# Column attention: GpSimd adds three of four chunks for the denominators, VectorE makes the lower part of the keys

### What is the reference?

```python
# d = 256 is split in 8 heads of 32; m = n = 512
qh = q.reshape(b * h, d // h, m)
kh = k.reshape(b * h, d // h, -1)
vh = v.reshape(b * h, c // h, -1)
scale = 1.0 / jnp.sqrt(jnp.asarray(d // h, dtype=q.dtype))
qk = jnp.einsum('bdm,bdn->bmn', qh, kh) * scale
sm = jax.nn.softmax(qk, axis=-1)
ret = jnp.einsum('bmn,bcn->bcm', sm, vh)
...
x = x + jnp.tanh(g_xattn[0]) * _L0_xattn_ref(_layernorm(x, axis=-1), ctx_2048, ctx_2048)
```

### Which lines change?

GpSimd also adds chunk 2 to the sum of chunks 0 and 1 (`add_third`), in its order between `residual(t - 2)` and `q_lo(t + 3)`. TensorE's product of ones with chunk 2 goes; chunk 3 starts the accumulation and the sums end it. `k_lo`, the subtraction that gives the lower part of the keys, moves from GpSimd to VectorE, in the loop after the reduction of pair 6 (`FIRST + 2`).

```diff
-    DENS = 3
+    DENS = 2
@@ block.gpsimd
-            def k_lo(t):
-                if t >= TILES:
-                    return
-                pool.wait_ge(k_hi_ready, t + 1)
-                nc.gpsimd.tensor_tensor(k_nat[:, t % 2, 1, :], ctx_nat[:, t % 3, :], k_nat[:, t % 2, 0, :],
-                                        ALU.subtract).then_inc(k_lo_ready, 1)
...
+            def add_third(t):
+                for h in every:
+                    pool.wait_ge(ring_read, item(t, 2, h) + 1)
+                    pool.wait_ge(summed, 2 * HEADS * t + h + 1)
+                    nc.gpsimd.tensor_tensor(sums[:, h, :], sums[:, h, :],
+                                            probs[:, (NT * t + 2) % CHUNKS, h, :], ALU.add).then_inc(summed, 1)
...
             for t in range(TILES):
-                k_lo(t + 3)
                 add_chunks(t)
                 residual(t - 2)
+                add_third(t)
                 q_lo(t + 3)
@@ block.scalar, exps
-                    if old % NT < 2:
-                        act.wait_ge(summed, HEADS * (old // NT) + h + 1)
+                    if old % NT < 3:
+                        act.wait_ge(summed, 2 * HEADS * (old // NT) + (HEADS if old % NT == 2 else 0) + h + 1)
                     elif h == 0:
-                        act.wait_ge(den_done, DENS * (old // NT) + old % NT - 1)
+                        act.wait_ge(den_done, DENS * (old // NT) + 1)
@@ block.vector
+            def k_lo(t):
+                if t >= TILES:
+                    return
+                dve.wait_ge(k_hi_ready, t + 1)
+                nc.vector.tensor_tensor(k_nat[:, t % 2, 1, :], ctx_nat[:, t % 3, :], k_nat[:, t % 2, 0, :],
+                                        ALU.subtract).then_inc(k_lo_ready, 1)
...
                     maximum(NT * HEADS * (t + 1) + AHEAD + i)
+                    if i == FIRST + 2:
+                        k_lo(t + 3)
@@ block.tensor
-                if k == 2:
-                    wait(pe, den_out, t)
+                wait(pe, den_out, t)
                 for h in range(HEADS):
                     mm = nc.tensor.matmul(ps_od[1][rows_of(h), :], c["ones"][:, 0:ROWS],
-                                          probs[:, (NT * t + k) % CHUNKS, h, :], start=(k == 2), stop=False)
+                                          probs[:, (NT * t + k) % CHUNKS, h, :], start=True, stop=False)
...
-                pe.wait_ge(summed, HEADS * t + HEADS)
+                pe.wait_ge(summed, 2 * HEADS * (t + 1))
...
                 numerator(t, 2)
-                denominator(t, 2)
```

More of the change, by code:

```diff
@@ L382, in _ @@
             pool.wait_ge(preset, 1)
-            k_lo(0)
             q_lo(0)
             stack_q(nc.gpsimd, 0)
-            k_lo(1)
             q_lo(1)
             stack_q(nc.gpsimd, 1)
-            k_lo(2)
             q_lo(2)
             for t in range(TILES):
-                k_lo(t + 3)
                 add_chunks(t)
                 residual(t - 2)
+                add_third(t)
                 q_lo(t + 3)
@@ L613, in strip_reciprocal @@
                 nc.vector.reciprocal(recip_strip[:], strip[:]).then_inc(strip_done, 1)
+            k_lo(0)
             for part in range(2):
+                if part == 1:
+                    k_lo(1)
                 for t in range(0 if part == 0 else 1, 1 if part == 0 else QUAD):
@@ L621, in _ @@
                 negated_mean(part)
+            k_lo(2)
             for n in range(HEADS * NT + AHEAD):
```

### Where does the old version spend its time?

The page is one execution under the profiler, slowest core; times in us unless marked ns, Lnnn a source line. Parts: engine busy times, 40 slices in busy tenths (PEclk is TensorE's granted clock), DMA queues, the critical chain, the costliest instruction groups (busy, mean ns, idle before and its releaser), DMA issues. The chain is left out here.

```text
span 1907.8 us, 28625 instructions
## 1 busy us (share of the span) xinstructions
PE 1753.1 (92%) x9576; PEld 1293.2 (68%) x9576; DVE 1227.5 (64%) x2504; ACT 810.8 (43%) x1484; POOL 730.0 (38%) x512
## 2 busy tenths in 40 slices
PE   5999999999996999999999427999999999999996
PEld 2555555555445888888887326888888878888885
DVE  6776677676547787787787465675555555555543
ACT  2777777777663343443442202323333323333331
POOL 6466655656551121121121103343434443535342
PEclk9999999999998999999999657999999999999998
DMA  6556656665512122212212302233444343424241
GB/s 172 155 152 169 155 152 167 159 165 143 158 53 86 59 69 75 77 63 76 80 59 74 132 0 89 89 117 106 136 119 130 101 122 99 127 94 127 94 110 23
DMA packets 137805, 206.73 MB, mean 108 GB/s; under 512 B 40408, under 2 KB 40408, under 8 KB 137696
## 3 DMA queue, kind: packets, MB, share of 16 engines
q1 hardware_dynamic: 108944, 161.82, 28.1%
q0 software_dynamic: 7808, 18.36, 4.7%
q10 hardware_dynamic: 20944, 25.14, 4.6%
HBM read 120.61 MB, written 33.80 MB: 81 GB/s over the span
## 5 line engine op out<-in xcount | busy, mean ns | idle before, releaser
L571 DVE TENSOR_REDUCE maxima<-ps_s 128x1 fp32r<-128x512 f32 x512 | 321.3, 680 | 153.8 <-PE ps_s L667 152.8
L1683 POOL TENSOR_TENSOR w_lo<-w_raw,w_hi 128x512 fp32r<-128x512 f32 x128 | 221.5, 1731 | 423.7 <-ACT w_hi L1676 407.5
L447 ACT ACTIVATE probs<-ps_st 128x512 f32<-128x512 f32 x512 | 270.5, 601 | 75.0 <-PE ps_st L675 72.3
L1841 ACT ACTIVATE hidden<-ps_h 128x512 f32<-128x512 f32 x128 | 76.6, 599 | 457.9 <-PE ps_h L1964 457.9
L667 PE MATMUL ps_s<-k_stack,q_stack 96*128 96x512 f32 x512 | 247.7, 490 | 18.3 <-DMA q_stack<-q_nat 8.9
L1891 DVE CAST hidden_hi<-hidden 128x512 fp32r<-128x512 f32 x128 | 56.8, 444 | 300.2 <-ACT hidden L1841 151.1
L667 PEld LDWEIGHTS ps_s<-k_stack,q_stack 96*128 96x128 f32 x512 | 158.4, 310 | 114.5 <-DVE maxima L571 52.5
L675 PE MATMUL ps_st<-q_stack,k_stack 97*128 97x512 f32 x512 | 208.5, 410 | 10.1 <-ACT probs L447 8.8
L1690 DVE TENSOR_TENSOR w_lo<-w_raw,w_hi 128x512 fp32r<-128x512 f32 x128 | 214.8, 1679 | 0.0
L1964 PE MATMUL ps_h<-rows_t_hi,w_hi 128*128 128x512 f32 x512 | 205.5, 401 | 2.1 <-DVE rows_t_lo L1869 1.4
L1964 PE MATMUL ps_h<-rows_t_lo,w_hi 128*128 128x512 f32 x512 | 203.1, 397 | 0.0
(11 more groups left out here) (254 smaller groups left out, 3387.5 us busy)
## 6 DMA issues: line engine op xcount, KB each, us to landing
w_raw<-in_L_ffn_W SPq DMA_DIRECT2D x64, 1024.0 KB, 7.3
k_stack<-k_nat SPq DMA_DIRECT2D x128, 128.0 KB, 2.8
q_stack<-q_nat SPq DMA_DIRECT2D x120, 128.0 KB, 2.6
ctx_nat<-in_ctx SPq DMA_DIRECT2D x32, 256.0 KB, 3.7
k_stack<-k_nat SPq DMA_DIRECT2D x128, 64.0 KB, 3.2
memt_d<-v_nat SPq DMA_DIRECT2D x32, 256.0 KB, 2.4
raw_up<-memt_d SPq DMA_DIRECT2D x16, 512.0 KB, 3.5
mem_raw<-in_ctx SPq DMA_DIRECT2D x16, 512.0 KB, 5.3
```

The lines of the kernel that those rows point to most:

```text
L447: nc.scalar.activation(probs[:, (NT * t + k) % CHUNKS, h, :], ps_st[n % RING][:], ACT.Exp, scale=SCALE).then_inc(ring_read, 1)
L571: nc.vector.tensor_reduce(maxima[:, h, j:j + 1], ps_s[n % RING][:], AX, ALU.max).then_inc(reduced, 1)
L1683: self.nc.gpsimd.tensor_tensor(self.w1[1][:, r], self.raw(t)[0], self.w1[0][:, r], ALU.subtract).then_inc(self.w1_lo_done, 1)
L1841: nc.scalar.activation(hidden[:, t % 2, :], ps_h[:, t % 2, :], ACT.Gelu).then_inc(gelu_done, 1)
```

### How fast was the old version?

| | |
|---|---|
| time, median of 3 runs | 1914.4 us (1909.14 to 1915.56) |
| the profiled execution | 1909.58 us, span 1907.8 us |
| busy in the span: TensorE, VectorE, ScalarE, GpSimd | 92%, 64%, 43%, 38% |
| busy from 200 to 300 us, inside the column attention | TensorE 97.06, VectorE 70.28, ScalarE 72.78, GpSimd 61.02 us |
| reductions of a 128x512 score tile in that stretch (16 a tile) | 98, mean 681 ns |
| transfers' share of the 16 engines in that stretch | 0.61 |
| a VectorE subtraction 128x512 into fp32r, later in the kernel | mean 726 ns |
| granted clock of TensorE in that stretch | 1.00 |

### What happened to the run time?

The kernel now needs 3.3% more time.

| | before | after |
|---|---|---|
| time, median of 4 runs | 1914.98 us | 1976.14 us (1970.04 to 1981.08) |
| ratio after to before | | 1.0327, 95% interval 1.0303 to 1.0350 |
| span of the profiled execution | 1907.8 us | 1969.5 us |
| TensorE busy, 200 to 300 us | 97.06 us | 87.31 us |
| GpSimd busy, 200 to 300 us | 61.02 us | 72.96 us |

A forecast was written before the change was run, and what follows sets the result against it. The prediction took a two-tile loop through GpSimd, SyncE and TensorE as the bound: 33 us growing to 38, less some 0.3 a tile, about 2.2 us a tile over some 30 tiles, 66 us, giving 1980 us (1935 to 2012).

The forecast's parts named there:

- TensorE's saving is worth nothing: Column attention: one ones-product group less, 0.89 us a tile or 28 us in 32 tiles, was expected to bring no gain.
- a loop that closes at nearly the same period: Column attention: GpSimd's additions and subtraction, SyncE's transfers and TensorE's products form a longer loop, 16.5 us a tile against 16.3.
- the loop of the kernel before: From product over the sums 10.8 us to query transfers, 14.3 to last maxima's issue, 2 to 3 landing, 5.6 back: 33 us.
- 5 us more make the loop 38 us, 19 a tile, less 0.3: Four more GpSimd additions ahead of the query's subtraction lengthen the two-tile loop; about 2.2 us a tile, 66 us over 30 tiles.
- The 0.3 us: Saving of some 0.3 us a tile, because the wait for the reciprocals vanishes.
- the maxima close the loop: Maxima land 2 to 3 us after SyncE's last issue and release the tile's fourth transposed product, 5.6 us before the sums' product.
- the key's subtraction costs little on VectorE: It filled GpSimd's idle time outside the loop; on VectorE, 70% busy, a like one takes 0.73 us.

### Why was the prediction right?

It forecast 1980 us, in a range from 1935 to 2012, and 1976.1 us was measured. The direction and the cause, the delayed subtraction, came out as forecast; that the figure came so near is in part luck, as two of its terms were off in opposite directions.

The main cause: the four additions of chunk 2 (4.98 us) stand in GpSimd's order ahead of the subtraction that makes the next queries, and so delay SyncE's whole list of transfers: from the product over the sums to the first transfer of the queries went 15.5 us instead of 10.8. TensorE's waits for what that list carries, queries and maxima, rose from 2.8 to 48.4 us over 500 us. Putting the subtraction back ahead of the additions, with nothing else changed, brought the kernel from 1976.1 to 1926.6 us. Putting four additions that nobody uses ahead of it in the kernel before took that from 1912.9 to 1963.5 us.

- That TensorE's saving is worth nothing though TensorE is 97% busy: right in the time. With the third chunk left out altogether, so that the saving came free, the kernel took 1919.3 us and not 1886. The reason given, a loop that closes at nearly the same period, is shown in part: of the 27 us saved in 30 tiles, 12.5 came back as waiting for the maxima (13.3 us instead of 0.8 over 500 us). The granted clock fell from 0.99 to 0.97 at the same time, and the other products became slower. Which of the two would have sufficed alone is open.
- That the loop of the kernel before takes 33 us for two tiles, 16.5 each: the period agrees, 16.66 us were measured over 30 tiles. By itself this doesn't show that the loop sets it, as TensorE waited only 2.8 us in 500 for the transfers of the loop.
- That 5 us more make the loop 38 us, 19 a tile, less 0.3: the size of the growth was off. One pass of the loop in the trace took 37.5 us, 18.8 a tile, near the forecast; over 30 tiles the tile took 18.54 us. The growth was 1.88 us a tile, 56.4 us in 30 tiles, where 2.2 and 66 were forecast. The 0.3 us were to come from GpSimd's wait for the reciprocals, which did not vanish (7.7 us in 500 before, 6.6 us after). With four unused additions in the kernel before, 4.38 us a tile, the growth was 1.75 where half would be 2.2; so less than half of the delay reaches the tile.
- That the maxima close the loop: this step failed in part. In the kernel after, TensorE waited 20.4 us for them and 28.0 us for the stacked queries, which the prediction did not count as a way of their own. With four unused additions in the kernel before, it waited 1.8 us for the maxima and 32.3 us for the queries, and the loss was nearly the same. When the last maxima were issued earlier, their wait vanished and the kernel became slower still, 1989.0 us. What all these ways share is the late start of SyncE's list. Which share each of them has was not separated.
- That the key's subtraction costs little on VectorE: right, 1916.1 us with that part alone, a ratio of 1.0025 (1.0008 to 1.0042).
- Not in the sum at all: the end of the stage. In the last tile nothing hides the additions, and TensorE waits 5.70 us for them once; the start of the stage adds 1.2 us. This and the smaller growth (9.6 us less than forecast) cancel for the most part, which is the luck.
- Not in the sum either: with the order mended, the kernel still stood at 1926.6 us, 0.8% above the one before. Its tile took 16.96 us, and ScalarE waited 17.2 us for GpSimd's sums; the likely reason, that GpSimd's own round (additions, the next tile's product over the sums, additions again) had become about as long as the loop, was not tested. With chunk 2 left out altogether the tile took 16.77 us, so that the additions in this order cost some 0.2 us a tile and 5.9 us once at the end. No order of GpSimd tried here makes the change pay.
- Not in the sum either: the clock. From 60 to 560 us the granted clock of TensorE was 0.92 on average, 0.99 in the kernel before; near 235 us TensorE worked only 0.46 of 3.7 us, waiting for the queries, and soon after it worked for 3.3 us at the lower level (1.2 GHz). By my estimate that takes some 35 us of TensorE's work at full clock in these 500 us. How much of it is part of the loss, and how much falls where TensorE would have waited anyway, the runs don't separate, as the clock was 0.94 or less in each run that had the delay.

### What carries over to other kernels?

Less work for an engine that is 97% busy may bring nothing, as here, where a loop closes at nearly the same period: before its work is cut, add up each chain that comes back to it, over two tiles if buffers reach that far, and compare it with the period. What is saved can come back as waiting and, after the pauses, as a lower clock. On an engine that works strictly in order, ask of each new operation what stands behind it: here four additions cost 50 us more ahead of the operation that feeds the transfers than behind it, where the whole change cost 14 us. A wait taken away at one exit of a delayed list of transfers came back at the next; what helped was a shorter way to the head of the list, not an earlier place for one of its items.

### What did the runs show that I had not expected?

A transfer held by its own wait delays everything behind it in the list. With the last maxima placed earlier, two transfers of maxima occupied SyncE's queue for 3.84 us where two mostly take 1.24 us, and ScalarE's waits for the context, further on in the list, rose from 20.9 to 61.4 us over 500 us.

VectorE's subtraction of 128x512 with both inputs in SBUF had a median of 0.68 us in 28 records and took 1.62 us at most. One of the long ones ran beside a GpSimd subtraction that had begun 0.25 us earlier:

```profile
228.76 1.28 POOL L349 TENSOR_TENSOR q_nat<-xhat,q_nat 128x512 fp32r<-128x512 f32 x1
...
229.01 1.59 DVE L609 TENSOR_TENSOR k_nat<-ctx_nat,k_nat 128x512 fp32r<-128x512 f32 x1
```

It ended 0.56 us after GpSimd's operation had, at 230.60 against 230.04. The Trainium skill, page "SBUF — State Buffer", section "SBUF: two separate sides", says that the two engines share a pair of ports under an exclusive lock which a VectorE operation with two SBUF inputs also needs against a GpSimd operation that reads SBUF. The trace agrees: started 0.25 us after the one, the other took nearly the rest of it plus its own time. All nine of the 28 that took over 0.69 us started while such a GpSimd subtraction ran, and each ended some 1.84 us after the start of that.

A GpSimd addition of 128x512 took 1.28 us (mean of 20) when its inputs were two tiles, and 1.04 us (mean of 24) when both inputs were the same tile. Why was not tried.
